# Three stage boundaries of an eight-stage network kernel: where the last addition or copy of a stage stands

## The chip, the cores and the metric

The kernel runs on one core of a Trainium2 chip. The metric is the device time of one execution in microseconds (us). The engines are written as in the profile: PE is TensorE's matmul side and PEld its weight loads, DVE is VectorE, ACT is ScalarE, POOL is GpSimd, SP issues the DMAs. L176 is line 176 of the kernel before.

## The reference, cut to what matters

The input `x` is 32 samples of 256 tokens by 128 channels in float32. Eight layers follow one another, each `x = x + layer(layernorm(x))`:

```python
x = x + spike_attention(layernorm(x))   # 16 heads, binary q and k, sigmoid weights
x = x + fp4_ffn(layernorm(x))           # blocks of 16 rounded to a grid, silu(gate) * up, 352 hidden
x = x + window_attention(layernorm(x))  # windows of 4 tokens, stride 2, 8 heads
x = x + fp4_ffn(layernorm(x))
x = x + hyena(layernorm(x))
x = x + ternary_ffn(layernorm(x))
x = x + gqa(layernorm(x))
x = x + ternary_ffn(layernorm(x))
```

fp4_ffn divides each block of 16 by its largest absolute value over 6, rounds to eight levels, and multiplies back, for the input and for the hidden values. The layernorm has no weights: `(x - mean) / sqrt(var + eps)` over 128 channels.

## The kernel before, in words

The whole `x` stays in the on-chip memory (`core.x`, 128 partitions by 32 samples by two halves by 128 channels). Each layer is a stage: a function that hands every engine its own program, written out by hand in the order of the calls; semaphores carry the dependencies. The first four stages share one block, so that the engines go from one stage into the next without a barrier, each at its own time. An engine executes in order: an instruction that waits holds up all that stands behind it on that engine.

Layernorm is in two parts. `take_stats(k)` (L176, four instructions of DVE for a pair of samples) puts the statistics of pair k into `st` once the pair has its new value. `scales_of` (L188 to L228, 19 small instructions) makes mean, 1/sqrt and shift for a range of samples. At the end of a stage the early scales cover samples 0 to 27 (`B - LATE`, with LATE = 4) and need the statistics of pairs 0 to 13; the late scales cover samples 28 to 31 and are done by DVE at the start of the next stage. The norm itself (`normalise_on`, L168) is on ACT in fp4 and window, one activation for each half of a sample.

Spike ends on PE with `weigh(127)` and `project(31)`; on DVE with the early scales, `output(31)` (L611, the copy that `project(31)` needs), `add(31)` (L233) and the statistics of pair 15.

fp4 works on pairs, 16 cycles. It starts on ACT with `norm(0)`, on DVE with the block maxima (L860), the grid steps (L865), the reciprocal (L869) and the divide (L874). ACT makes the shrunk copy and the absolute value of the quotient (L971, L972). DVE rounds up (L880) and back (L885) and multiplies back (L891); PE turns the result (L1039), ACT copies it (L985), and PE multiplies by the gate and up weights (L1047, L1048). ACT's silu (L990), DVE's product (L856), the same quantising of h, the transposes of h (L1058), their copies (L995, L996) and the down projection (L1069) follow. The down projection accumulates onto `x` in the bank (L1065), so the residual (L1000, ACT) is only a copy of the bank into `x`. In the first fp4 stage ACT ends with `copy_h(15, 1)` and `residual(15)`, and DVE with the early scales and the statistics of pair 15, which wait for that residual. The second fp4 stage (with `scratch`) sends each pair to DRAM and back, and does its statistics afterwards.

Window starts on ACT with a table load for Exp (`load_table`, L163), `norm(0)`, `norm(1)` and `copy_x(0)` (L1233); on PE with the transposes (L1270) and the projections (L1274) of a sample; ACT copies them (L1238, L1241) and DVE forms the products (L1159), which PE sums over heads (L1289). DVE does the late scales before its first products. Window works on 16 pairs; DVE weighs (L1186), POOL joins halves (L1145), PE projects (L1313, L1317), DVE adds (L1195) and takes the statistics. The loop ends, for r = 15, with `add(14)`; the early scales and `add(15)` come behind the loop. `project(15)` on PE waits for `add(14)`, since both use one bank.

Of the kernel before, what the change touches and what calls it, by code (L numbers as in the profile page):

```python
# [39 lines left out]
LATE = 4  # L40
# [27 lines left out]
class Core:  # L68


    def __init__(self, nc, ctx, B, wf, wcols):
# [27 lines left out]
        self.count, self.spent = 0, []  # L99
        self.block = self.block_ctx = self.before = None  # L100

    def open_block(self):
# [4 lines left out]
    def close_block(self):  # L107

        self.block_ctx.close()
        self.block = self.before = None  # L110

    def wait_early_scales(self, eng):
# [418 lines left out]
def spike_attention(core):  # L531
# [4 lines left out]
    with ExitStack() as ctx:  # L536
# [34 lines left out]
        def _(dve):  # L571
# [40 lines left out]

            def add(s):
                reach(dve, y_ps, s + 1)
                dve.wait_ge(biased, s + 1)
                core.add(dve, s, front[:, 0:2 * C]).then_inc(added, 1)

            def stats(k):
                reach(dve, added, 2 * k + 2)
                core.take_stats(dve, k).then_inc(stats_ok, 1)  # L620
# [29 lines left out]
            output(B - 1)  # L650
            add(B - 1)
            stats(n_k - 1)

# [141 lines left out]
def fp4_ffn(core, scratch=None):  # L795
# [5 lines left out]
    with ExitStack() as ctx:  # L801
# [50 lines left out]
        def _(dve):  # L852
# [65 lines left out]
            reach(dve, normed, 1)  # L918
            divide(x_stream, inverses(x_stream, grid_steps(x_stream, block_maxima(x_stream))))
            send_x(0, round_back(x_stream, round_up(x_stream, nth_x(0))))  # L920
            core.wait_stats(dve, B // 2)
# [36 lines left out]
            if scratch is None:  # L958
                early_scales()
            stats(n_k - 1)  # L960
            if scratch is not None:
                early_scales()
# [4 lines left out]
        def _(act):  # L967
# [29 lines left out]

            def residual(k):
                reach(act, y_ps, 2 * k + 2)
# [27 lines left out]
            copy_h(n_k - 1, 1)  # L1027
            residual(n_k - 1)

# [67 lines left out]
def window_attention(core):  # L1097
# [5 lines left out]
    with ExitStack() as ctx:  # L1103
# [45 lines left out]
        def _(dve):  # L1149
# [41 lines left out]

            def add(r):
                reach(dve, y_ps, r + 1)
# [3 lines left out]
                core.take_stats(dve, r).then_inc(stats_ok, 1)  # L1197

            core.wait_stats(dve, B // 2)
            core.scales_of(dve, late, B - LATE, B).then_inc(late_ok, 1)  # L1200
# [3 lines left out]
            for r in range(PAIRS):  # L1204
# [8 lines left out]
                if r % 2 == 1 and ahead:  # L1213
                    softmax(r // 2 + 1)
                if r:
                    add(r - 1)
            reach(dve, stats_ok, PAIRS - LATE // 2)
            core.scales_of(dve, early, 0, B - LATE).then_inc(early_ok, 1)
            add(PAIRS - 1)

        @block.scalar
        def _(act):
# [27 lines left out]
            norm(0)  # L1250
            norm(1)
            act.wait_ge(zeroed, 1)
            for s in range(B):
# [1087 lines left out]
```

## Time and profile before

| | |
|---|---|
| median of 3 runs | 1970.22 us (1966.71 to 1972.82) |
| the profiled execution | 1970.31 us |
| its span in the profile | 1967.9 us |
| PE busy / weight loads | 1622.0 us (82%) / 1099.0 us |
| DVE busy | 1491.6 us (76%) |
| ACT busy | 1148.6 us (58%) |
| POOL busy | 280.3 us (14%) |
| mean granted TensorE clock | 0.938 of full speed |

The profile is of one execution. Times in it run from the start of the span, and 2.4 us of the execution's own time lie around the span. A row in order of time gives start, duration, engine, line, operation, what it writes and reads, how many instructions are merged into the row (x4), and in brackets how long the engine sat idle before it and what released it. A row by stretch gives the stretch, its length, and for each engine in the order PE, PEld, DVE, ACT, POOL the busy time with the number of instructions; then the clock granted to TensorE as a share of 2.4 GHz (1.00 is 2.4 GHz and 0.50 is 1.2 GHz), the busy share of the DMA engines and the GB/s.

### The profile page before, as it was taken

Reading aid. Unit: us, or ns where it says so; the run is one execution under the profiler, and the core shown is the slowest. Engines: PE = TensorE matmul, PEld = TensorE weight load, DVE = VectorE, ACT = ScalarE, POOL = GpSimd, SP = SyncE. Lnnn points to the kernel's source line nnn. Section 1 sums busy time; section 2 is a strip of 40 time slices with the busy share of each in tenths; the row PEclk is TensorE's granted clock in tenths of the full one; section 3 lists DMA queues with packets and bytes.
Section 4 is the critical chain, followed back from the end, with each engine's and each line's share of the span. In section 5 each row is a group of like instructions: output and inputs, shape, how many; then the busy total and the mean of one; then the engine's idle time right before and its main releaser. Section 6 shows DMA issues by size and latency. Waiting matters only on the chain. (4 is left out here: it accounts for less than half of the span.)

```text
span 1967.9 us, 42803 instructions
## 1 busy us (share of the span) xinstructions
PE 1622.0 (82%) x16577; PEld 1099.0 (56%) x16577; DVE 1491.6 (76%) x3304; ACT 1148.6 (58%) x2041; POOL 280.3 (14%) x424
## 2 busy tenths in 40 slices
PE   3999997777777888857777676787989999999889
PEld 2444443455554666645555455445756777777666
DVE  6655555899995888879899777557874888888766
ACT  2888887566654232145566389323873655655487
POOL 2000000100000233300000011440011222222200
PEclk9999998899997999988899799998986999999989
DMA  5000000000000000001011110691000000000011
GB/s 191 2 2 2 2 2 1 1 1 0 0 1 0 1 1 1 1 6 33 30 40 32 53 55 1 205 348 59 0 0 2 2 3 3 3 3 3 2 32 53
DMA packets 60231, 58.07 MB, mean 30 GB/s; under 512 B 1936, under 2 KB 59536, under 8 KB 59792
## 3 DMA queue, kind: packets, MB, share of 16 engines
q1 hardware_dynamic: 60048, 55.52, 8.8%
q8 instruction: 128, 2.10, 0.5%
q14 instruction: 55, 0.45, 0.1%
HBM read 46.73 MB, written 8.78 MB: 28 GB/s over the span
## 5 line engine op out<-in xcount | busy, mean ns | idle before, releaser
L662 ACT ACTIVATE spike_w<-banks 128x1024 f32<-128x1024 f32 x256 | 244.6, 1025 | 42.3 <-PE banks L697 41.2
L1999 ACT ACTIVATE gqa_pr<-banks 128x768 f32<-128x768 f32 x128 | 104.0, 813 | 84.3 <-PE banks L2131 84.3
L1047 PE MATMUL banks<-wguT,fp_xqT 128*128 128x352 f32 x256 | 124.7, 575 | 25.9 <-ACT fp_xqT L985 22.0
L711 PE MATMUL banks<-spike_w,spike_vp 128*32 128x256 f32 x2048 | 137.9, 387 | 3.2 <-ACT spike_w L662 1.4
L1899 POOL TENSOR_TENSOR gqa_pr<-gqa_pr 128x256 f32<-128x256 f32 x128 | 92.9, 726 | 299.2 <-ACT gqa_pr L1999 299.2
L1145 POOL TENSOR_TENSOR window_halves<-window_weighted 128x512 f32<-128x512 f32 x48 | 71.0, 1494 | 384.8 <-DVE window_weighted L1186 384.7
L1926 DVE RECIPROCAL gqa_total<-gqa_total 128x128 f32<-128x128 f32 x128 | 119.9, 941 | 1.5 <-ACT gqa_total L2005 1.5
L176 DVE BATCH_NORM_STATS2 st<-x 128x6 f32<-128x128 f32 (+1 forms) x512 | 110.0, 280 | 12.1 <-DMA x<-scratch 7.5
L1713 DVE SCALAR_TENSOR_TENSOR ternary_hl<-banks,ternary_hr 128x512 fp32r<-128x512 f32 x128 | 82.6, 687 | 43.7 <-ACT ternary_hr L1757 43.2
L1911 DVE TENSOR_REDUCE gqa_nmx<-banks 128x2 f32<-128x256 f32 x128 | 52.1, 407 | 81.4 <-PE banks L2120 81.4
L1048 PE MATMUL banks<-wguT,fp_xqT 128*128 128x352 f32 x256 | 112.4, 525 | 0.0
L1058 PE MATMUL banks<-weights,fp_hq 128*128 128x128 f32 (+1 forms) x384 | 58.7, 293 | 63.3 <-DVE fp_hq L891 48.7
L1069 PEld LDWEIGHTS banks<-wdT,fp_hqT 128*128 128x128 f32 (+1 forms) x768 | 93.3, 195 | 16.4 <-issue 16.4
L990 ACT ACTIVATE fp_sg<-banks 128x704 f32<-128x704 f32 x64 | 48.1, 751 | 83.6 <-PE banks L1048 83.6
L1069 PE MATMUL banks<-wdT,fp_hqT 128*128 128x128 f32 (+1 forms) x768 | 93.1, 278 | 0.0
L1058 PEld LDWEIGHTS banks<-weights,fp_hq 128*128 128x128 f32 (+1 forms) x384 | 46.0, 145 | 80.3 <-DVE fp_hq L891 73.1
L1912 DVE TENSOR_REDUCE gqa_nmx<-banks 128x2 f32<-128x512 f32 x128 | 87.0, 679 | 0.0
L1047 PEld LDWEIGHTS banks<-wguT,fp_xqT 128*128 128x128 f32 x256 | 53.6, 232 | 59.1 <-ACT fp_xqT L985 30.1
L1587 DVE TENSOR_TENSOR hyena_g<-banks,hyena_g 128x128 f32<-128x128 f32 x128 | 49.0, 439 | 48.6 <-PE banks L1560 48.6
L2126 PE MATMUL banks<-gqa_q,gqa_kv 32*128 32x256 f32 x512 | 84.4, 403 | 0.0
L711 PEld LDWEIGHTS banks<-spike_w,spike_vp 128*32 128x32 f32 x2048 | 53.6, 109 | 53.5 <-ACT spike_w L662 23.7
L1757 ACT ACTIVATE ternary_hr<-banks 128x512 fp32r<-128x512 f32 x128 | 70.0, 595 | 22.9 <-PE banks L1803 22.9
(268 smaller groups left out, 4429.6 us busy)
## 6 DMA issues: line engine op xcount, KB each, us to landing
hyena_toep<-filters SPq DMA_DIRECT2D x64, 512.0 KB, 8.8
x<-in_x SPq DMA_DIRECT2D x4, 1024.0 KB, 12.8
scratch<-x SPq DMA_DIRECT2D x16, 256.0 KB, 2.1
x<-scratch SPq DMA_DIRECT2D x16, 256.0 KB, 2.7
out<-x SPq DMA_DIRECT2D x16, 256.0 KB, 2.3
weights<-in_wf SPq DMA_DIRECT2D x1, 1679.0 KB, 8.3
raw_weights<-in_wr SPq DMA_DIRECT2D x1, 1120.0 KB, 13.8
raw_weights<-in_wr SPq DMA_DIRECT2D x1, 995.5 KB, 12.8
```

The costliest lines, as they stand in the source:

```text
L176: last = dve.bn_stats(self.st[:, k * 2 + u, half, :], self.x[:, k * 2 + u, half, :])
L662: act.activation(w[:, u % RING, 2 * half:2 * half + 2, :, :].rearrange("p g m n -> p (g m n)"), banks_of(u, half).rearrange("p a n -> p (a ...
L711: last = pe.matmul(outs[32 * g:32 * g + 32, :], vp[:, s % 2, mh, UNITS * g + j, :], w[:, u % RING, g, mh, :], start=(j == 0 and mh == 0), ...
L1047: pe.matmul(gate[:, half, :], xT_half, core.wguT[:, 0:FFN], start=True, stop=True)
L1048: last = pe.matmul(up[:, half, :], xT_half, core.wguT[:, FFN:2 * FFN], start=True, stop=True)
L1058: last = pe.transpose(out[0:n], hflat[:, half * FFN + f0:half * FFN + f0 + n], ident)
L1069: last = pe.matmul(y[u][:, half * C:(half + 1) * C], hqT[0:n, u, t, half * P:(half + 1) * P], core.wdT[0:n, t, :], start=False, stop=(t == ...
L1899: pool.tensor_tensor(at[:, :, ROW:ROW + P], at[:, :, P:L], at[:, :, L:ROW], ALU.add).then_inc(merged, 1)
L1912: dve.tensor_reduce(nmx[:, n % 2, 1, heads], ps[:, b:b + 2, P:ROW], AX, ALU.max, negate=True).then_inc(maxed, 1)
L1926: last = dve.reciprocal(total[:, n % 2, cols], total[:, n % 2, cols])
L1999: act.activation(pr[:, n % 2, u, :, 0:ROW], Y2, ACT.Exp).then_inc(expd, 1)
L2126: pe.matmul(Y[i][:, 0:L], kv[r, n_p % KV, 0:P], q[r, n_p % KV, t_p, :], start=False, stop=False, skip_group_check=True)
```

## The change

The core keeps two closures, `last_residual` (for ACT) and `last_add` (for DVE). A stage stores its last step there, and the next stage calls it where it wants it; what is left over is run when the block closes.

- Spike to fp4: `add(31)` and the statistics of pair 15 are stored; fp4's DVE program runs them behind its first divide.
- First fp4 stage to window: `residual(15)` is stored, and window's ACT program runs it behind `norm(0)` and `norm(1)`, hence behind the load of the Exp table too. The statistics of pair 15 are stored as well and run first thing in window's DVE program, the place in DVE's order that they had.
- Window to the second fp4 stage: `add(15)` with its statistics is stored and runs behind fp4's first divide. The early scales move in front of `add(14)`.

The second fp4 stage, hyena, ternary and gqa are as they were.

```diff
     def close_block(self):
+        @self.block.scalar
+        def _(act):
+            self.finish_residual(act)
+        @self.block.vector
+        def _(dve):
+            self.finish_add(dve)
         self.block_ctx.close()
+    def finish_residual(self, act):
+        if self.last_residual is not None:
+            self.last_residual(act)
+        self.last_residual = None
+    def finish_add(self, dve):
+        if self.last_add is not None:
+            self.last_add(dve)
+        self.last_add = None
...
 spike, vector
             output(B - 1)
-            add(B - 1)
-            stats(n_k - 1)
+            def last_add(dve):
+                add(B - 1, dve)
+                stats(n_k - 1, dve)
+            core.last_add = last_add
...
 fp4, vector
             divide(x_stream, inverses(x_stream, grid_steps(x_stream, block_maxima(x_stream))))
+            core.finish_add(dve)
             send_x(0, round_back(x_stream, round_up(x_stream, nth_x(0))))
...
             if scratch is None:
                 early_scales()
-            stats(n_k - 1)
-            if scratch is not None:
+                def last_stats(dve):
+                    dve.wait_ge(added, n_k)
+                    core.take_stats(dve, n_k - 1).then_inc(stats_ok, 1)
+                core.last_add = last_stats
+            else:
+                stats(n_k - 1)
                 early_scales()
...
 fp4, scalar
             copy_h(n_k - 1, 1)
-            residual(n_k - 1)
+            if scratch is None:
+                core.last_residual = lambda act: residual(n_k - 1, act)
+            else:
+                residual(n_k - 1)
...
 window, vector
+            core.finish_add(dve)
             core.wait_stats(dve, B // 2)
             core.scales_of(dve, late, B - LATE, B).then_inc(late_ok, 1)
...
+                if r == PAIRS - 1:
+                    reach(dve, stats_ok, PAIRS - LATE // 2)
+                    core.scales_of(dve, early, 0, B - LATE).then_inc(early_ok, 1)
                 if r:
                     add(r - 1)
-            reach(dve, stats_ok, PAIRS - LATE // 2)
-            core.scales_of(dve, early, 0, B - LATE).then_inc(early_ok, 1)
-            add(PAIRS - 1)
+            core.last_add = lambda dve: add(PAIRS - 1, dve)
...
 window, scalar
             norm(0)
             norm(1)
+            core.finish_residual(act)
             act.wait_ge(zeroed, 1)
```

## Rows read from the trace of the kernel before

**Rows 1.** Busy time by stretch: length, then busy of PE, PEld, DVE, ACT, POOL, clock.
```profile
343.20:597.20 254.00, 189.00 (x916) 133.88 (x916) 238.69 (x440) 149.06 (x276) 8.93 (x14) 0.91 0.00 1
```

**Rows 2.** VectorE in order of time, spike to fp4: start, duration, instruction, [idle before].
```profile
328.90 0.42 DVE L233 TENSOR_TENSOR x<-x,banks 128x256 f32<-128x256 f32 x1 [0.80 <-PE banks L720]
...
330.14 0.67 DVE L860 TENSOR_REDUCE fp_x_max<-fp_xn 128x32 f32<-128x512 f32 x1
...
333.36 0.69 DVE L880 SCALAR_TENSOR_TENSOR fp_xn<-fp_xa,fp_xu 128x512 f32<-128x512 f32 x1 [1.22 <-ACT fp_xa L972]
```

**Rows 3.** ScalarE in order of time, spike to fp4.
```profile
326.33 1.65 ACT L168 ACTIVATE fp_xn<-x,shift,rstd 128x128 f32<-128x128 f32 x4
```

**Rows 4.** TensorE in order of time, spike to fp4.
```profile
335.55 1.11 PE L1039 MATMUL banks<-weights,fp_xq 128*128 128x128 f32 x4 [6.70 <-DVE fp_xq L891]
```

**Rows 5.** Busy time and granted clock (PEclk) in a stretch behind that boundary.
```profile
333.00:342.00 9.00, 5.76 (x12) 3.23 (x12) 4.63 (x22) 3.73 (x7) 0.00 (x0) 0.50 0.00 0
```

**Rows 6.** ScalarE in order of time, fp4 to window.
```profile
597.21 0.60 ACT L1000 ACTIVATE x<-banks 128x512 f32<-128x512 f32 x1 [4.19 <-PE banks L1069]
597.83 1.28 ACT L163 ACT_TABLE_LOAD   x1
...
599.23 1.63 ACT L168 ACTIVATE window_xn<-x,shift,rstd 128x128 f32<-128x128 f32 x4
600.77 0.36 ACT L1233 ACTIVATE window_xnT<-banks 128x256 f32<-128x256 f32 x1
```

**Rows 7.** VectorE in order of time, fp4 to window.
```profile
597.84 0.87 DVE L176 BATCH_NORM_STATS2 st<-x 128x6 f32<-128x128 f32 x4 [3.41 <-ACT x L1000]
...
604.35 1.83 DVE L1159 TENSOR_TENSOR window_prod<-window_qk 128x768 f32<-128x768 f32 x2 [2.54 <-ACT window_v L1241]
```

**Rows 8.** TensorE in order of time, fp4 to window.
```profile
600.15 0.44 PE L1270 MATMUL banks<-weights,window_xn 128*128 128x128 f32 x2 [2.97 <-ACT window_xn L168]
601.18 2.23 PE L1274 MATMUL banks<-window_xnT,weights 128*128 128x256 f32 x6 [0.60 <-ACT window_xnT L1233]
604.46 0.66 PE L1270 MATMUL banks<-weights,window_xn 128*128 128x128 f32 x2 [1.05 <-ACT window_v L1241]
605.60 2.93 PE L1274 MATMUL banks<-window_xnT,weights 128*128 128x256 f32 x6 [0.47 <-ACT window_xnT L1233]
...
610.49 1.56 PE L1274 MATMUL banks<-window_xnT,weights 128*128 128x256 f32 x6 [0.47 <-ACT window_xnT L1233]
```

**Rows 9.** VectorE in order of time, window to fp4.
```profile
833.61 3.88 DVE L1186 TENSOR_TENSOR window_weighted<-banks,window_v 128x512 f32<-128x512 f32 x6
839.30 0.69 DVE L1195 TENSOR_TENSOR x<-x,banks 128x512 f32<-128x512 f32 x1 [1.82 <-PE banks L1317]
...
840.81 0.24 DVE L188 TENSOR_TENSOR norm_gap<-st 128x56 f32<-128x56 f32 x1
...
844.72 0.68 DVE L1195 TENSOR_TENSOR x<-x,banks 128x512 f32<-128x512 f32 x1
...
846.51 0.69 DVE L860 TENSOR_REDUCE fp_x_max<-fp_xn 128x32 f32<-128x512 f32 x1 [0.21 <-ACT fp_xn L168]
...
849.75 0.69 DVE L880 SCALAR_TENSOR_TENSOR fp_xn<-fp_xa,fp_xu 128x512 f32<-128x512 f32 x1 [1.22 <-ACT fp_xa L972]
```

**Rows 10.** TensorE in order of time, window to fp4.
```profile
840.13 0.47 PE L1313 MATMUL banks<-biases,windows_of 128*128 128x512 f32 x1 [0.87 <-DVE x L1195]
...
851.95 1.12 PE L1039 MATMUL banks<-weights,fp_xq 128*128 128x128 f32 x4 [8.67 <-DVE fp_xq L891]
```

**Rows 11.** ScalarE's residuals in the second fp4 stage, first and seventh of seven.
```profile
883.13 0.60 ACT L1000 ACTIVATE x<-banks 128x512 f32<-128x512 f32 x1 [0.38 <-PE banks L1069]
...
981.96 0.60 ACT L1000 ACTIVATE x<-banks 128x512 f32<-128x512 f32 x1 [0.39 <-PE banks L1069]
```

**Rows 12.** Busy time and granted clock of two single cycles of that stage.
```profile
965.00:981.80 16.80, 12.44 (x58) 8.70 (x58) 14.77 (x28) 9.61 (x18) 0.00 (x0) 0.90 0.10 31
1012.60:1028.00 15.40, 12.36 (x59) 8.65 (x58) 14.95 (x28) 9.75 (x19) 0.00 (x0) 0.89 0.11 36
```

More of the change, by code:

```diff
@@ L100, in __init__ @@
         self.block = self.block_ctx = self.before = None
+        self.last_residual = self.last_add = None
     def open_block(self):
@@ L611, in output, with add @@
                 dve.tensor_copy(oT[:, s % 2, :], outs).then_inc(o_sb, 1)
-            def add(s):
+            def add(s, dve=dve):
                 reach(dve, y_ps, s + 1)
@@ L616, in add, with stats @@
                 core.add(dve, s, front[:, 0:2 * C]).then_inc(added, 1)
-            def stats(k):
+            def stats(k, dve=dve):
                 reach(dve, added, 2 * k + 2)
@@ L996, in copy_h, with residual @@
                 act.activation(hqT[0:96, u, 2, :], hT[0:96, 1, 0:L], ACT.Copy).then_inc(hT_sb, 1)
-            def residual(k):
+            def residual(k, act=act):
                 reach(act, y_ps, 2 * k + 2)
@@ L1190, in weigh, with add @@
                 last.then_inc(weighed, 1)
-            def add(r):
+            def add(r, dve=dve):
                 reach(dve, y_ps, r + 1)
```

## The prediction, made before the changed kernel ran

> **What bounds the kernel now.** I began with the busy time by stretch. In the first fp4 stage VectorE is busy 238.69 of 254.00 us while TensorE is busy 189.00 of them [rows 1]. A stage runs at its own rhythm once it is filled, and the boundaries between stages are latency: a chain of single instructions that hand over from engine to engine, with the others idle. So the second thing I read was the order in time of each engine around the three boundaries that the change touches: spike to fp4 at 326 to 344 us, fp4 to window at 593 to 610 us, window to fp4 at 833 to 852 us. The reader should look in each for the instruction with which the new stage begins, and for what its engine did just before it. Last I read whole cycles of the fp4 stages, because they show how the time of a cycle moves when nothing in it is changed.
>
> Nothing is computed more or less: no arithmetic instruction is added or removed, and no DMA is moved. What each boundary is worth is how much earlier the first transpose of the new stage reaches TensorE and what comes after it. There is one core and nothing with a due time of its own, so what a boundary saves should reach the end.
>
> **Boundary one, spike to fp4.** VectorE waits 0.80 us for the last projection, adds at 328.90, takes the statistics, and only at 330.14 begins the first block maxima of fp4 [rows 2]. It copied the last output before that and was through with it at 328.90 - 0.80 = 328.10. The norms which the maxima read lie on ScalarE from 326.33 to 327.98 [rows 3], so they are ready. In the new order the maxima start at 328.10: 330.14 - 328.10 = 2.05 us earlier. The addition and statistics now stand between divide and round-up. There VectorE is idle for 1.22 us, waiting for ScalarE's two passes [rows 2]. The moved work takes 330.14 - 328.90 = 1.24 us from its start to the next instruction, and consecutive instructions of VectorE overlap by some 0.1 us in these rows, so it just fits. If that cover were gone, up to 1.24 us would be lost; I take 0. What was late, the quantised x, starts TensorE's transposes at 335.55 after 6.70 us of idleness [rows 4], and those and all behind them come 2.05 us earlier.
>
> Clock here: the granted clock is 0.50 (1.2 GHz) from 333 to 342 us [rows 5], after TensorE had stood idle since 328.85. The idle stretch shrinks from 6.70 to 4.65 us. I take the same slow clock for the same matmuls, which is 0 us more. The other bound is that all of the 5.76 us busy in that row run at 2.4 GHz, half the time, 2.9 us more gain. Nearest to the case is the row itself, so I stay at 0.
>
> **Boundary two, fp4 to window.** ScalarE ends its copy of h at 597.21 - 4.19 = 593.02, waits for the down projection until 597.21, writes the residual, loads the Exp table (1.28 us, to 599.11), and then does the norms (599.23 to 600.86); copy_x(0) starts at 600.77 [rows 6]. In the new order the table load comes at 593.05 and ends at 594.35. The early scales on VectorE are done at 597.84 - 3.41 = 594.43 [rows 7]. The four norms run from about 594.6 to 596.25, inside ScalarE's old wait, with 0.9 us to spare. The residual stays at 597.21 and its successor may start at about 597.7. TensorE ends the projection at 600.15 - 2.97 = 597.18 and transposes at once, 0.44 us, to 597.62 [rows 8]. The copy came 0.18 us behind the transposes before (600.77 against 600.59), so it now starts at 597.80. That is 2.97 us earlier.
>
> The load is the one price on which the Trainium skill and the row differ. In the rows the norms start 0.12 us behind the load's end, and a dummy activation lies even between them [rows 6]. The Trainium skill (ScalarE: Activation LUTs, What ACT_TABLE_LOAD costs) counts 1.28 us and a drain of about 1.38 us for a switch. By that the norms would end at 597.6, the residual would slip by 0.4 us, and the boundary would give an estimated 2.6 us instead of 2.97; the row decides.
>
> VectorE's order does not change here, only the place in the code: statistics at 597.84 and late scales until 604.35 - 2.54 = 601.81 [rows 7]. The first products can't start before that, so they gain 2.5 us, not 2.97. But the path of this start is TensorE and ScalarE passing samples to each other; sum_heads(0) needs the products only after the second sample's projections, and by then they are done. So the DVE bound costs 0.
>
> Clock: the six projections take 2.23 us for the first sample, 2.93 us for the second and 1.56 us in the steady stage [rows 8], so the clock fell in the middle of the first block, after 2.97 us of idleness. That idleness is now gone, and the first block comes 3 us earlier, straight behind the down projection. I take it at 1.56, plus 0.22 us for the second transposes (0.66 against 0.44): 0.9 us more. The second block I leave at 2.93. Bounds: 0 if the clock falls as before, and 0.9 + 1.37 = 2.3 us if it stays. Taken: 2.97 + 0.9 = 3.9 us, between 3.0 and 5.2.
>
> **Boundary three, window to fp4.** The last six weigh operations end at 837.49. Then VectorE waits 1.82 us for the projection of pair 14, adds (839.30), does the early scales from 840.81 on, and adds the last pair at 844.72; fp4's maxima start at 846.51, 0.21 us after VectorE is free, on the norms [rows 9]. New order: the scales come at 837.42 and take 844.72 - 840.81 = 3.91 us, to 841.33, so they lie in the old wait and beyond. Norms and maxima move with the scales, 840.81 - 837.42 = 3.39 us, if VectorE is free: pair 14's addition and statistics take 840.81 - 839.30 = 1.51 us from 841.33, to 842.84, while the maxima come at 846.51 - 3.39 = 843.12. It is free.
>
> The price is on TensorE. The projection of the last pair waits for the addition of pair 14: it starts at 840.13, 0.83 us behind 839.30, and it ended 8.67 us before 851.95, at 843.28, so 3.15 us [rows 9, 10]. With the addition at 841.33 it runs from 842.16 to 845.31. The last addition, now behind the divide, waits for that. The divide would be through at 849.75 - 1.22 - 3.39 = 845.14; the addition starts at 845.33 and, with its statistics, holds VectorE for 1.51 us by the same pair of rows, to 846.84. The round-up was at 849.75, so it gains 2.9 us, not 3.39: the addition put forward costs 0.5 us, and the rest stays. Transposes and gate matmuls follow. Clock: idleness shrinks from 8.67 to about 3.8 us; again I take 0 extra, with up to 2.9 us as at boundary one.
>
> **Sum.** 2.05 + 3.9 + 2.9 = 8.85 us. The profiled execution took 1970.31 us, which is the median of the runs shown (1970.22) within 0.1 us. 1970.3 - 8.85 gives 1961.5 us, 0.45% less. The fall beneath which a measurement of this kernel tells nothing is about 0.3%, 5.9 us; the three runs before lie 6.1 us apart.
>
> **Rivals.** A: the cycle length of fp4 gives part of it back. The cycles are not all alike. From 883.13 to 981.96 six of them take 98.83 us, 16.5 each [rows 11]; a later one takes 15.4 [rows 12]. Two whole cycles at the same mean clock (0.90 and 0.89) and nearly the same busy times take 16.8 and 15.4 us: it matters where in the cycle the slow stretch falls, not how long it is. The change shifts both fp4 stages by 2 to 9 us against that pattern. Each more long cycle costs 1.4 us. Three more leave 8.85 - 4.2 = 4.65 us: 1965.7, within 0.3%. For it: the mechanism is in the rows and explains the spread of the runs, some four such cycles. Against: it draws both ways. The Trainium skill (TensorE: Matmul & The Clock Gate, What's actually happening) says that the gate's timing does not restart with the kernel, which agrees with three executions of one program lying 6.1 us apart; then such cycles would mostly be scatter, and medians see little of them.
>
> B: the same the other way. The long cycles of the second fp4 stage, 98.83 - 6 * 15.4 = 6.4 us in all, vanish, or the clock stays up at the first matmuls of one fp4 stage: 1961.5 - 5 = 1956.5, up to 1955.
>
> C, slower: the first fp4 stage, which has no long run of slow cycles now, falls into it. Beyond 8.85 / 1.4 = 6.3 more long cycles the change is a loss, and with eleven of its sixteen the loss is 11 * 1.4 - 8.85 = 6.5 us: 1976.8. For it: nothing forbids it, and the second stage did six in a row. Against: it fell out again by itself.
>
> D: a boundary does not do what it says. If the window stage's start hung on VectorE, the second would give 2.5 us, and with the clocks as before the sum would be 2.05 + 2.5 + 2.9 = 7.45 us: 1962.9. That is still outside 0.3%, so D needs a second mishap to matter. That the residual, a Copy behind the Exp load, brings a table load of its own is excluded: copy_x(0), a Copy, follows that load without one [rows 6].
>
> **How the numbers follow.** The forecast with D's variant, 1958.5 to 1964.4: 0.67. B, below 1958.5: 0.10. A, 1964.4 to 1976: 0.19. C, above: 0.04. The likeliest is 1961.5. The range 1956.5 to 1967 leaves out C, about a third of A and about a third of B, 0.15 or so in all. Faster by over 0.3% (below 1964.4) 0.77, within 0.3% 0.19, slower 0.04.
>
> **What the profile after would show.** Step one: maxima directly behind the output copy, and add and statistics in the gap before the round-up, which then has less than 0.1 us of idleness. Step two: table load and norms inside ScalarE's wait for the projection, transposes within 0.1 us of its last matmul, and a first block of six in about 1.6 us. Step three: scales directly behind the last weigh, last projection some 2 us later against the weigh than before, and the last addition waiting for it. I would be wrong if the first silu of an fp4 stage, or the third sample of window, did not come earlier by the amounts named, or if the cycles between boundaries changed in number of long ones by more than three.

## The result, and the profile after

The changed kernel takes 1958.98 us (median of 5 runs, 1956.16 to 1960.07) against 1970.22 us before (median of 5, 1966.71 to 1972.82). The ratio is 0.9944 with a 95% interval of 0.9927 to 0.9962: 11.2 us or 0.56% less. Forecast were 1961.5 us and 8.85 us less. The profiled execution took 1960.07 us with a span of 1957.8.

Busy times hardly move: PE 1614.7 us against 1622.0, DVE 1492.2 against 1491.6, ACT 1148.4 against 1148.6, mean clock 0.944 against 0.938. The gain is in pauses and in the clock. Line numbers shift in the changed kernel: L1039 of before (transposes of x) is L1074 there, the gate and up matmuls are L1082 and L1083, the residual L1032, window's copy_x L1270, its transposes L1308, its projections L1312, weigh L1221, addition L1230, last projection L1351 and L1355.

**Boundary one.** Two more rows of VectorE of the kernel before, the copy of the last output and the first product of fp4 (silu(gate) times up):

```profile
327.67 0.42 DVE L611 COPY spike_oT<-banks 128x256 f32<-128x256 f32 x1 [1.95 <-PE banks L711]
...
343.24 0.89 DVE L856 TENSOR_TENSOR fp_h<-fp_sg,banks 128x704 f32<-128x704 f32 x1 [4.78 <-ACT fp_sg L990]
```

VectorE of the changed kernel in order of time, the counterpart of [rows 2]:

```profile
327.30 0.42 DVE L632 COPY spike_oT<-banks 128x256 f32<-128x256 f32 x1 [1.93 <-PE banks L736]
327.65 0.69 DVE L885 TENSOR_REDUCE fp_x_max<-fp_xn 128x32 f32<-128x512 f32 x1
...
329.59 0.41 DVE L254 TENSOR_TENSOR x<-x,banks 128x256 f32<-128x256 f32 x1
...
330.89 0.69 DVE L905 SCALAR_TENSOR_TENSOR fp_xn<-fp_xa,fp_xu 128x512 f32<-128x512 f32 x1
...
339.81 0.89 DVE L881 TENSOR_TENSOR fp_h<-fp_sg,banks 128x704 f32<-128x704 f32 x1 [3.81 <-ACT fp_sg L1022]
```

The maxima stand directly behind the copy of the last output. Addition and statistics fill the gap before the round-up, which shows no idle time in brackets any more. From the copy's start to the round-up it is 3.59 us; before it was 333.36 - 327.67 = 5.69. That is 2.10 us, against 2.05 forecast. TensorE, the counterpart of [rows 4], with its first gate and up matmuls:

```profile
333.08 1.12 PE L1074 MATMUL banks<-weights,fp_xq 128*128 128x128 f32 x4 [4.59 <-DVE fp_xq L916]
334.89 1.54 PE L1082 MATMUL banks<-wguT,fp_xqT 128*128 128x352 f32 x2 [0.69 <-ACT fp_xqT L1017]
...
337.39 1.00 PE L1082 MATMUL banks<-wguT,fp_xqT 128*128 128x352 f32 x2
338.23 0.76 PE L1083 MATMUL banks<-wguT,fp_xqT 128*128 128x352 f32 x2
```

The pause is 4.59 us (6.70 before), and the transposes still need 1.12 us. But the third and fourth pair of matmuls take 1.00 and 0.76 us, where the kernel before has 1.38 for each: the clock is back before they end. Busy time and granted clock of the changed kernel in the two parts of the stretch of [rows 5], which was at 0.50 all through:

```profile
333.00:339.00 6.00, 5.21 (x12) 2.95 (x12) 2.60 (x20) 3.41 (x6) 0.00 (x0) 0.59 0.00 0
339.00:342.00 3.00, 1.16 (x4) 0.87 (x5) 2.19 (x3) 0.76 (x1) 0.00 (x0) 1.00 0.00 0
```

This gives 0.96 us more, so that the first product of fp4 comes 12.51 us behind the copy instead of 15.57. That part is not constant: in the second trace of the same kernel (below) it is 13.44 us, and the clock gives nothing.

**Boundary two.** ScalarE, the counterpart of [rows 6], and TensorE, that of [rows 8]:

```profile
591.85 1.28 ACT L184 ACT_TABLE_LOAD   x1
...
593.28 1.65 ACT L189 ACTIVATE window_xn<-x,shift,rstd 128x128 f32<-128x128 f32 x4
596.00 0.60 ACT L1032 ACTIVATE x<-banks 128x512 f32<-128x512 f32 x1 [1.07 <-PE banks L1104]
596.50 0.38 ACT L1270 ACTIVATE window_xnT<-banks 128x256 f32<-128x256 f32 x1
```

```profile
595.80 0.38 PE L1308 MATMUL banks<-weights,window_xn 128*128 128x128 f32 x2
596.93 1.56 PE L1312 MATMUL banks<-window_xnT,weights 128*128 128x256 f32 x6 [0.74 <-ACT window_xnT L1270]
599.54 0.41 PE L1308 MATMUL banks<-weights,window_xn 128*128 128x128 f32 x2 [1.05 <-ACT window_v L1278]
600.42 1.56 PE L1312 MATMUL banks<-window_xnT,weights 128*128 128x256 f32 x6 [0.47 <-ACT window_xnT L1270]
602.39 1.07 PE L1327 MATMUL banks<-window_prod,weights 128*32 128x256 f32 x16 [0.40 <-DVE window_prod L1194]
```

Table load and norms lie in the wait for the projection, which has 1.07 us left of 4.19. copy_x(0) starts 0.50 us behind the residual; before it was 3.56. TensorE goes from the down projection to the transposes without a pause, and both samples' six projections take 1.56 us, where [rows 8] had 2.23 and 2.93. The last row is the first sum over heads: TensorE waits 0.40 us for VectorE's products. From the last residual to the fourth sample's products it is 610.30 - 596.00 = 14.30 us against 616.50 - 597.21 = 19.29: 4.99 us, where 3.9 were forecast. And it goes on. The first batch's product sums, weight spreads and projections before the first addition of window were partly at the low clock before (the granted clock is 0.50 from 625.9 to 636 us); now that part takes 36.85 us instead of 39.25, another 2.40 us that no term of the sum had. From there to the last six weighs both kernels need the same, 177.85 and 177.86 us.

**Boundary three.** VectorE, the counterpart of [rows 9], and TensorE, that of [rows 10]:

```profile
825.00 3.88 DVE L1221 TENSOR_TENSOR window_weighted<-banks,window_v 128x512 f32<-128x512 f32 x6
828.79 0.25 DVE L209 TENSOR_TENSOR norm_gap<-st 128x56 f32<-128x56 f32 x1
...
829.13 1.33 DVE L211 TENSOR_TENSOR norm_spread<-st 128x56 f32<-128x56 f32 x1
...
833.78 0.68 DVE L1230 TENSOR_TENSOR x<-x,banks 128x512 f32<-128x512 f32 x1
...
835.58 0.69 DVE L885 TENSOR_REDUCE fp_x_max<-fp_xn 128x32 f32<-128x512 f32 x1 [0.21 <-ACT fp_xn L189]
...
840.18 0.69 DVE L1230 TENSOR_TENSOR x<-x,banks 128x512 f32<-128x512 f32 x1 [2.58 <-PE banks L1355]
...
841.69 0.67 DVE L905 SCALAR_TENSOR_TENSOR fp_xn<-fp_xa,fp_xu 128x512 f32<-128x512 f32 x1
```

```profile
827.82 2.84 PE L1355 MATMUL banks<-weights,window_halves 128*128 128x128 f32 x24
834.61 0.77 PE L1351 MATMUL banks<-biases,windows_of 128*128 128x512 f32 x1 [3.96 <-DVE x L1230]
835.17 4.97 PE L1355 MATMUL banks<-weights,window_halves 128*128 128x128 f32 x24
843.87 1.11 PE L1074 MATMUL banks<-weights,fp_xq 128*128 128x128 f32 x4 [3.73 <-DVE fp_xq L916]
```

The scales are where they should be, directly behind the weighs. Two things are not. One of their instructions, at 829.13, takes 1.33 us instead of 0.25. And the last projection takes 4.97 us where the one before it takes 2.84: TensorE had waited 3.96 us, and the granted clock is 0.50 from 833 to 839 us, where it was 1.00 during the last projection of the kernel before. So the last addition waits 2.58 us, and the round-up comes 16.69 us behind the start of the last six weighs, against 16.14 before. The boundary costs 0.55 us in this execution; 2.9 us of gain were forecast.

**The books.** Up to the first product of the second fp4 stage (859.27 us before, 851.19 now) the changed kernel is 8.08 us ahead. Its parts: 0.37 us that it is ahead at the copy of the last spike output already, 3.06 for boundary one with its clock, 0.59 in the first fp4 cycle, minus 2.81 in the cycles of the first fp4 stage, 4.99 and 2.40 for boundary two, minus 0.53 for boundary three. The minus 2.81 is rival A at work: cycles of 16.8 us instead of 15.35, three of them now where one stood before. The remaining 2.0 us of the 10.1 that the spans differ by arise behind the second fp4 stage, where no code differs. Nothing was run to explain them, but from the first product of that stage's last pair to the end of the span the fourteen traces of this document take 864.9 to 872.3 us, with the same code, so 2.0 us is within what this part varies by.

### The profile page after: what moved, and what is told of

The parts are those of the page before. It is cut to its first block and busy times, and to the rows that moved or that the text cites. A ratio compares the mean times of both kernels' runs of the same rounds, so it can differ in the third digit from the quotient of the medians.

```text
span 1957.8 us, 42803 instructions
## 1 busy us (share of the span) xinstructions
PE 1614.7 (82%) x16577; PEld 1095.5 (56%) x16577; DVE 1492.2 (76%) x3304; ACT 1148.4 (59%) x2041; POOL 280.4 (14%) x424
## 3 DMA queue, kind: packets, MB, share of 16 engines
HBM read 46.73 MB, written 8.78 MB: 28 GB/s over the span
## 5 line engine op out<-in xcount | busy, mean ns | idle before, releaser
L1082 PE MATMUL banks<-wguT,fp_xqT 128*128 128x352 f32 x256 | 124.6, 575 | 25.8 <-ACT fp_xqT L1017 22.0
L1083 PE MATMUL banks<-wguT,fp_xqT 128*128 128x352 f32 x256 | 112.4, 525 | 0.0
L1082 PEld LDWEIGHTS banks<-wguT,fp_xqT 128*128 128x128 f32 x256 | 53.9, 234 | 58.9 <-ACT fp_xqT L1017 30.1
```

Source lines behind the costliest of these rows:

```text
L1082: pe.matmul(gate[:, half, :], xT_half, core.wguT[:, 0:FFN], start=True, stop=True)
L1083: last = pe.matmul(up[:, half, :], xT_half, core.wguT[:, FFN:2 * FFN], start=True, stop=True)
```

## The experiments

All kernels were timed beside the kernel before. The runs of the kernel before range over 11 to 13 us (1961.96 to 1973.39 in the first set, 29 runs, median 1967.88; medians 1966.40 and 1966.90 in the other two), so times are compared within a set or as ratios, and where a fraction of a us matters I measure distances in the trace between two marked instructions. One distance is used for boundary three: from the end of the last weigh to fp4's first transposes. Before the change it is 851.95 - 837.49 = 14.46 us; in the changed kernel 14.99 in this trace.

**Each boundary alone.** Theory: latencies that add up. Rival: drift of the clock pattern.

```diff
 e1: boundaries two and three undone
-                core.last_residual = lambda act: residual(n_k - 1, act)
+                residual(n_k - 1)
...
-                if r == PAIRS - 1:
-                    reach(dve, stats_ok, PAIRS - LATE // 2)
-                    core.scales_of(dve, early, 0, B - LATE).then_inc(early_ok, 1)
                 if r:
                     add(r - 1)
-            core.last_add = lambda dve: add(PAIRS - 1, dve)
+            reach(dve, stats_ok, PAIRS - LATE // 2)
+            core.scales_of(dve, early, 0, B - LATE).then_inc(early_ok, 1)
+            add(PAIRS - 1)
 e2: one and three undone; one by
-            core.last_add = last_add
+            last_add(dve)
 e3: one and two undone
```

> The first boundary alone: spike's last addition behind fp4's first divide, everything else in the order of before. Theory (each boundary is a latency that adds up, read in the trace at its own place): from the copy of the last output (L611 of before) to the round-up (L880) 5.69 us become 3.59, a saving of 2.1 us, as in the trace after; the time falls by 2 to 3 us, clock included. Rival (the whole gain is drift of the TensorE clock pattern): the distance is the same and the time moves by less than 1 us or by any amount. In total: 1967 to 1968 us by the theory.

> The second boundary alone: the residual behind the two norms of window. Theory: copy_x(0) comes directly behind the residual, 0.5 us instead of 3.56 us behind its start, and because TensorE has no pause the clock stays at 2.4 GHz for the first samples; from the residual's start to the fourth sample's products 19.3 us before become 14.3; with the batch behind it (2.4 us between there and the first addition of window) the boundary gives 5 to 7.5 us: 1963 to 1965 us. Rival (order alone, clock as before): 3 us, 1967 us.

> The third boundary alone: the early scales one addition forward and the last addition behind the divide. Theory from the trace after: the last projection starts later and at half the clock, so the six last weigh operations and fp4's first round-up are 16.7 us apart instead of 16.14: no gain, 1970 to 1971 us. Rival, my prediction's step: 2.9 us earlier, 1967.3 us.

Measured, in one set: boundary one 1965.35 us, ratio 0.9989 (0.9977 to 1.0); boundary two 1962.25, ratio 0.9964 (0.9950 to 0.9978); boundary three 1968.94, ratio 0.9998 (0.9982 to 1.0013). The product of the ratios is 0.9951, the whole change 0.9944. So boundary two carries most of it, boundary one some 2 us (its interval just touches 1), and boundary three nothing that can be measured. The distances agree: 3.59 us to the round-up with boundary one alone, 14.30 us from the residual to the fourth products with two alone, 14.24 at boundary three with three alone, where the last projection again runs at the low clock (4.47 us). With two alone the 36.85 us up to the first addition are there as well. e1 and e3, which leave boundary two as it was, show 18.34 and 18.33 us there, not 19.29: the one place varies by 1 us between executions. Against these two the new order gains 4.0 us there, not 4.99.

**The scales back.** The change with the early scales behind the addition of pair 14 again.

> The whole change, with the early scales of window back behind the addition of pair 14; the last addition stays behind the divide. Theory: that addition was hidden behind the norms anyway, so from the last six weighs to the round-up it is 16.14 to 16.5 us as before, and the whole is as fast as the change: 1958 to 1960 us. Rival: if the scales forward are worth the 2.9 us that I predicted, this is 2.9 us slower than the change: 1962 us.

1955.86 us, ratio 0.993 (0.9914 to 0.9946), in the set of e1 to e3, which doesn't hold the change itself. By its ratio it is as fast as the whole change or a little faster (0.9944, overlapping intervals), and under the 1958 to 1960 us that I expected. That it would be 2.9 us slower is out. The distance came out otherwise: 19.36 us from the first weigh to the round-up, not 16.14 to 16.5. The profiled execution, the slowest of six with 1962.73 us, fell into another clock pattern. TensorE of this kernel:

```profile
825.60 2.08 PE L1342 MATMUL banks<-window_attn,window_head_rows 64*128 64x256 f32 x8 [1.56 <-DVE window_weighted L1221]
...
828.20 4.65 PE L1354 MATMUL banks<-weights,window_halves 128*128 128x128 f32 x24
...
845.72 1.11 PE L1074 MATMUL banks<-weights,fp_xq 128*128 128x128 f32 x4 [8.85 <-DVE fp_xq L916]
```

Here the projection of pair 14 takes 4.65 us instead of 2.84. With the scales behind that addition everything waits for it: 16.7 us from the last weigh to the transposes. So with the scales in their old place this boundary takes 14.46 us or 16.7 us, by the clock of that execution.

**The change again, with three others.** The second set begins with the changed kernel itself.

> The changed kernel itself, once more, beside the other kernels of this call, so that they can be compared on one chip. About 1959 us; 16.0 to 16.7 us from the first of window's last six weigh operations to fp4's first round-up at the third boundary.

1955.74 us (1954.82 to 1961.25), ratio 0.9942 (0.9920 to 0.9963), and 14.24 us at boundary three, last projection 4.47 us. The 0.9944 is repeated.

```diff
 e5: the stored addition one place later
-            core.finish_add(dve)
             send_x(0, round_back(x_stream, round_up(x_stream, nth_x(0))))
+            core.finish_add(dve)
```

> The changed kernel with the stored last addition one place later: behind fp4's first multiply-back instead of behind its first divide. Theory (at the third boundary the addition, waiting for the late projection, holds up the round-up, and that alone eats what the early scales won): the round-up comes 13.8 to 14.0 us behind the first of the last six weighs instead of 16.7, TensorE's transposes 16.0 us behind it instead of 18.9, and the time falls by 2.5 to 3 us against the changed kernel. At the first boundary nothing changes. Rival (the projection itself blocks TensorE, so the transposes can't come earlier): less than 1 us.

1953.05 us (1950.90 to 1955.44), ratio 0.9923 (0.9903 to 0.9944). The median is 2.7 us under that of the change in the same set, as expected, though the intervals of the ratios overlap. VectorE and TensorE of this kernel at boundary three:

```profile
838.48 0.69 DVE L905 SCALAR_TENSOR_TENSOR fp_xn<-fp_xa,fp_xu 128x512 f32<-128x512 f32 x1 [1.22 <-ACT fp_xa L1004]
...
839.93 0.69 DVE L916 SCALAR_TENSOR_TENSOR fp_xq<-fp_xn,fp_x_max 128x512 f32<-128x512 f32 x1
840.54 0.68 DVE L1230 TENSOR_TENSOR x<-x,banks 128x512 f32<-128x512 f32 x1
```

```profile
834.27 0.47 PE L1351 MATMUL banks<-biases,windows_of 128*128 128x512 f32 x1 [1.90 <-DVE x L1230]
834.58 4.46 PE L1355 MATMUL banks<-weights,window_halves 128*128 128x128 f32 x24
840.67 0.66 PE L1074 MATMUL banks<-weights,fp_xq 128*128 128x128 f32 x4 [1.63 <-DVE fp_xq L916]
```

The round-up at 838.48 waits only for ScalarE, although the projection runs until 839.04 and still at the low clock. The transposes come 12.15 us behind the last weigh, 2.1 us sooner than in the change's second trace and 2.8 sooner than in its first. From the first weigh I had expected 13.8 to 14.0 us to the round-up and 16.0 to the transposes; it is 14.78 and 16.97, because the last two weighs waited 1.07 us for TensorE here. The last kernel below (e11) has the same code at this boundary and no such wait, and its trace gives 13.80 and 16.00 us, 12.13 behind the last weigh. The rival, that the projection itself blocks the transposes, is out: TensorE waits 1.63 us for the quantised x.

**The last projection kept warm.** Four idle matmuls before it.

```diff
+            for _ in range(4):
+                pe.matmul(dots, ident, core.x[:, 0:2, :, :].rearrange("p u h c -> p (u h c)"), start=True, stop=True)
             project(PAIRS - 1)
```

> The changed kernel with four idle matmuls (128x128 by 128x512, result overwritten later) in TensorE's pause ahead of the last projection of window. They add work and take no result away. Theory (the clock falls in the 3.96 us pause and the 24 matmuls then take 5.0 us instead of 2.84): projection back to 2.84 us, round-up 2 us earlier, 1957 us. Rival (the lateness comes from the addition of pair 14 alone): projection as long as in the change, no gain or a loss.

1955.99 us, ratio 0.9937 (0.9915 to 0.9959): no gain against the change's 1955.74. TensorE (the idle matmuls are L1384):

```profile
834.01 3.60 PE L1384 MATMUL banks<-x,weights 128*128 128x512 f32 x8
837.05 0.79 PE L1351 MATMUL banks<-biases,windows_of 128*128 128x512 f32 x1
837.68 2.84 PE L1355 MATMUL banks<-weights,window_halves 128*128 128x128 f32 x24
844.25 1.11 PE L1074 MATMUL banks<-weights,fp_xq 128*128 128x128 f32 x4 [3.73 <-DVE fp_xq L916]
```

The projection is back to 2.84 us. The trace to hold beside it is e5's, whose projection of pair 14 is just as slow (4.66 us): there a pause of 1.90 us is left open and the last projection takes 4.46 us, here the pause is filled and the clock stays up. The other traces fall in line. With a pause of 0.87 or 0.94 us the last projection takes 2.84 us (seven traces, the kernel before among them), with 1.90 us 4.46 (e5), with 3.95 to 4.34 us 4.47 to 4.97 (five, the change twice), and with the pause filled 2.84. So it is the open pause behind which the projection runs slow. But the idle matmuls, begun late because the projection of pair 14 ran at the low clock in this execution, end at 837.6, 1.7 us after the addition of pair 14 was done (835.22 + 0.68), and the gain is spent on them. The mechanism is confirmed, but the 2 us that I had expected from it did not come.

**The scales cut in two.** Variances ahead of the addition of pair 14, the rest behind it, the stored addition behind the multiply-back.

```diff
...
                 if r == PAIRS - 1:
                     reach(dve, stats_ok, PAIRS - LATE // 2)
-                    core.scales_of(dve, early, 0, B - LATE).then_inc(early_ok, 1)
-                if r:
+                    early.link(dve, core.variances(dve, early, 0, B - LATE))
+                    plus(r - 1)
+                    core.scales_rest(dve, early, 0, B - LATE).then_inc(early_ok, 1)
+                    pair_stats(r - 1)
+                elif r:
                     add(r - 1)
```

> The early scales at the third boundary cut in two: the eight instructions of the variances ahead of the addition of pair 14, the rest behind it and its statistics last; the stored addition behind the first multiply-back. Theory: the addition of pair 14 comes about 6.3 us behind the first of the last six weighs (5.7 before the change, 8.8 in it), TensorE's pause stays under 2 us, its clock at 2.4 GHz, and the transposes come 16.2 us behind, 2.6 us earlier than in the change: 1956 us. Rival: the same as the addition behind the multiply-back with the scales whole, within 0.5 us.

1955.29 us, ratio 0.9934 (0.9912 to 0.9955): not better than the scales whole. The last projection is at 2.84 us, as forecast, but the projection of pair 14 was at the low clock (4.67 us), the addition came only at 832.88 after a wait of 1.72 us, and the transposes 14.42 us behind the last weigh, where e5 has 12.15. The forecast of 16.2 us from the first weigh missed by 3 us (19.24). With the addition of pair 14 ahead of part of the scales, that part waits for TensorE, and at the low clock the wait is long. In an execution with a fast projection of pair 14 this kernel may do better; none was traced.

**The long instruction.** One wait more before the scales.

```diff
                 if r == PAIRS - 1:
+                    reach(dve, joined, 3 * PAIRS)
                     reach(dve, stats_ok, PAIRS - LATE // 2)
```

> The changed kernel with one wait more: window's early scales also wait until GpSimd has joined the last halves. Theory (the third instruction of the scales is held up while GpSimd's last join runs): the instruction at L211 takes 0.25 us instead of 1.33, the scales as a whole begin about 1.5 us later and need 3.9 us instead of 5.0. Rival (the 1.33 us is something else, code or memory of its own): it stays at 1.3 us. One look, the time says nothing.

VectorE of this kernel:

```profile
828.72 0.26 DVE L209 TENSOR_TENSOR norm_gap<-st 128x56 f32<-128x56 f32 x1 [1.38 <-POOL window_halves L1180]
...
829.07 0.25 DVE L211 TENSOR_TENSOR norm_spread<-st 128x56 f32<-128x56 f32 x1
...
832.63 0.68 DVE L1230 TENSOR_TENSOR x<-x,banks 128x512 f32<-128x512 f32 x1
```

The kernel was run once (1953.75 us), for its trace. The same instruction takes 0.25 us. In the changed kernel GpSimd's last joins ran from 826.35 to 830.35 and the held instruction ended at 830.46; before the change the joins ended at 838.84, ahead of the scales at 840.81. So the 1.1 us is GpSimd's: the price of moving the scales under its work. The two scales instructions ahead of the held one, of the same kind, took 0.25 us each in the changed kernel (the second starts within 0.01 us of the join), and the join beside them took 1.39 us instead of 1.27 in this run. By the Trainium skill (SBUF — State Buffer, SBUF: two separate sides) an instruction of VectorE with two operands in this memory and one of GpSimd that reads it exclude each other, and the one that starts first holds the other up for its whole length; the trace agrees, 1.33 us against 0.25. Waiting is no cure: the scales begin 1.46 us later and take 3.91 us instead of 4.99, so that the addition of pair 14 comes 9.16 us behind the first of the last six weighs instead of 8.78.

**The second boundary's clock by itself.** The kernel before, with three idle matmuls in its 2.97 us pause.

```diff
+            for _ in range(3):
+                pe.matmul(dots, ident, core.x[:, 0:2, :, :].rearrange("p u h c -> p (u h c)"), start=True, stop=True)
             for s in range(4):
                 front(s)
```

> The kernel before, its order untouched, with three idle matmuls (result overwritten later) in TensorE's 2.97 us pause between the first fp4 stage and window. Theory (half of what the second boundary gives is the clock, which no longer falls for want of a pause): the first two samples' six projections take 1.56 us, and from the last residual to the fourth products it is 17.0 to 17.3 us instead of 18.3 to 19.3, with 36.9 us instead of 39.25 from there to the first addition; 2 to 4.5 us faster than before. Rival (all of the 5 us comes from the order): 18.3 to 19.3 and 39.25 as before.

1959.74 us against 1966.90, ratio 0.9964 (0.9948 to 0.998): as much as the order of the second boundary brings (0.9964 too), without moving anything. TensorE:

```profile
592.59 3.56 PE L1069 MATMUL banks<-wdT,fp_hqT 128*128 128x128 f32 x24
595.99 2.74 PE L1322 MATMUL banks<-x,weights 128*128 128x512 f32 x6
599.12 0.44 PE L1270 MATMUL banks<-weights,window_xn 128*128 128x128 f32 x2 [0.39 <-ACT window_xn L168]
600.16 1.56 PE L1274 MATMUL banks<-window_xnT,weights 128*128 128x256 f32 x6 [0.60 <-ACT window_xnT L1233]
...
603.66 1.56 PE L1274 MATMUL banks<-window_xnT,weights 128*128 128x256 f32 x6 [0.47 <-ACT window_xnT L1233]
```

Both blocks of projections take 1.56 us. From the residual to the fourth products it is 16.97 us, and 37.25 us from there, instead of 19.29 and 39.25. That is 2.3 and 2.0 us by the clock alone (1.4 and 2.0 against the 18.33 us of e1 and e3); moving the norms gives 4.99 and 2.40. So of the 7.4 us of boundary two some 4.3 can be had by the clock, or 3.4 of 6.4. The order adds about 3: e9 and the change differ by 16.97 - 14.30 and 37.25 - 36.85, together 3.07 us. The 7.2 us between the medians is more than the 3.4 to 4.3 us that the trace shows at the boundary, and its interval (3.9 to 10.2 us) holds the upper figure only just. This trace also has one long cycle in the second fp4 stage where the one before has five, which is another 5.5 us; whether the idle matmuls bring that about or chance does, no run here tells.

**The scales back, the addition behind the multiply-back.**

> The stored addition behind the first multiply-back, but the early scales of window back behind the addition of pair 14. Tells what the scales forward are worth once the addition is out of the way. Theory: from the end of the last weigh to fp4's transposes 14.4 us as before the change, or 16.8 us where the clock is low for the projection of pair 14, against 12.2 us with the scales forward: 2 to 3 us slower than that, 1956 us. Rival (the scales forward are worth nothing): the same, 1953 us.

1955.85 us, ratio 0.9941 (0.9922 to 0.9959). 14.45 us from the last weigh to the transposes, with the clock high at the projection of pair 14. Only both together, the scales forward and the addition out of the way, shorten the boundary: 12.15 us in e5, 12.13 in e11. Each alone leaves it at 14.2 to 15.0. In time this is 2.8 us between medians of two sets (1955.85 and 1953.05), with overlapping intervals.

**A warm start of the first fp4 stage,** on top of e5.

```diff
+            if scratch is None:
+                for _ in range(5):
+                    pe.matmul(ps[:, 4, :], ident, core.x[:, 0:2, :, :].rearrange("p u h c -> p (u h c)"),
+                              start=True, stop=True)
             turn_x(0)
```

> The stored addition behind the first multiply-back, and five idle matmuls in TensorE's pause of 4.6 us before the first transposes of the first fp4 stage. Theory (the first gate matmuls run at 1.2 GHz because of that pause): the first eight gate and up matmuls take 2.6 us instead of 4.1 to 5.1, from the last output copy to the first product 10.5 us instead of 12.5 to 13.4; about 2 us faster than without them. Rival (idle matmuls delay the transposes or change only later cycles): no gain, 1953 us or more.

1951.16 us (1947.71 to 1952.97), ratio 0.9910 (0.9890 to 0.9930). TensorE:

```profile
328.79 4.46 PE L1110 MATMUL banks<-x,weights 128*128 128x512 f32 x10
333.54 0.66 PE L1074 MATMUL banks<-weights,fp_xq 128*128 128x128 f32 x4 [0.29 <-DVE fp_xq L916]
334.88 0.86 PE L1082 MATMUL banks<-wguT,fp_xqT 128*128 128x352 f32 x2 [0.69 <-ACT fp_xqT L1017]
...
336.76 0.76 PE L1083 MATMUL banks<-wguT,fp_xqT 128*128 128x352 f32 x2
```

The first gate and up matmuls take 2.6 us instead of 5.0 before and 4.1 in the change; the first product comes 10.70 us behind the copy of the last output instead of 12.5 to 13.4 in the kernels that have the same order without them. But the lead does not last in this trace. The first fp4 stage has four long cycles here and one in e5, and its last residual comes 267.18 us behind the copy of the last output, against 266.47 in e5. In time e11 is 1.9 us under e5 (1951.16 and 1953.05, in two sets, with overlapping intervals), so a gain from the warm start alone is not shown. e11 has the lowest median of the study, 15.7 us under the kernel before, and by the ratios 0.34% faster than the change, whose interval it still touches (its upper end 0.9930, the change's lower end 0.9927).

## Why the prediction held, point by point

**Boundary one, 2.05 us:** measured 2.10, and 2.1 in every trace: copy to round-up is 5.68 or 5.69 us in the old order and 3.58 or 3.59 in the new. The moved work fits into the gap as worked out. The clock term, taken as 0, was 0.96 us in this execution, inside its bound of 2.9, and 0.03 in the second trace of the change. From the copy to the first product it is 14.58 to 15.58 us in four traces with the old order, on average 15.26, and 12.51 to 13.44 in nine with the new one and no idle matmuls, on average 13.00. The average gain is 2.27 us, so a clock term of 0 was nearly right on average, and most of the 0.96 belongs to this one execution.

**Boundary two, 3.9 us:** the order's 2.97 us is right. That the products on VectorE cost nothing is not quite: they start at 600.51, directly behind the late scales, and TensorE waits 0.40 us for them. The load cost what the row said, not what the Trainium skill (ScalarE: Activation LUTs, What ACT_TABLE_LOAD costs) counts: 593.28 less 591.85 is 1.43 us from load to norms, the dummy activation included, and the early scales, which the norms need too, end only at 593.25. The term that was too small is the clock. Up to the fourth sample I had 0.9 us for it, with the second block of projections left slow; it was 2.0 against the trace before and 1.1 against e1 and e3. The first batch behind it I did not follow at all, and there it was another 2.4, against all three of these traces. That is about half of what the change brings at this boundary, and e9 shows it by itself.

**Boundary three, 2.9 us:** this step failed. The chain was right: scales forward, addition of pair 14 behind them, last projection behind it, last addition waiting, round-up held up by it. Two prices in it were wrong. I gave the projection its old 3.15 us although its pause grew, by my own times from 0.87 to 2.9 us and in the trace to 3.96, and looked for the clock only behind the boundary; at the low clock it took 5.5 us. And I laid the scales beside GpSimd's joins at their old 3.91 us; they took 5.0, so that the addition of pair 14 came 8.8 us behind the first of the last six weighs and not 7.7. The last addition waited 2.58 us for the projection where I had 0.2. Measured to the round-up: minus 0.55 and plus 0.2 us in the two traces of the change, ratio 0.9998 alone. So my own sign of being wrong came about: the product behind the first silu of the second fp4 stage did not come earlier (26.19 us behind the first of the last six weighs, 25.66 before). The scales forward may pay where the projection of pair 14 falls on the low clock: 13.9 us in e6 against 16.7 in e4, though e6 has the idle matmuls as well, so that is no clean comparison.

**Sum.** 8.85 us forecast, 11.2 measured, 10.1 between the two traces. A boundary that gave nothing is more than made up by 3.5 us of clock that I had left out at boundary two and 1 at boundary one. The total was right partly because two errors of opposite sign met, and that was luck. Rival A (more long cycles) happened in the trace, minus 2.8 us, and did not decide. Nor is it a rule: from the copy of the last output to the last residual of the first fp4 stage it is 268.8 to 274.8 us in the four traces with the old order and 266.5 to 269.1 in the nine with the new one. Rival D, that a boundary does not do what it says, came true for the third and not for the second, which it named; there only 0.40 us of it occurred. C did not occur in any of fourteen traces: the most long cycles of the first fp4 stage were four.

## What to carry to other kernels

When work is moved across a pause of TensorE, price the pause as well as the work: a pause that grows can slow the matmuls behind it (2.84 us became 4.97), and one that closes can speed up those of the next 50 us. Moving a step forward on one engine is worth nothing if the step displaced by it feeds another engine, and the result of that comes back into the same path; put the displaced step's last consumer out of the path too. And an order read from one execution is a sample: check a boundary in several traces before its distance is called a constant.

## What the runs showed of the hardware that I had not expected

Idle matmuls can be worth their place. Three, in a pause of 2.97 us, made a kernel with nothing else changed 0.36% faster. Four, where the pause was shorter than thought, gained nothing, and five in front of the first fp4 stage brought the first product 1.8 to 2.7 us forward, and no lead was left at the end of that stage.

One VectorE instruction of 0.25 us was held for 1.33 us by a GpSimd addition, in every trace that had them side by side (the change twice, e3, e5, e6, e7, e11: 1.33 or 1.34 us), and was 0.25 us in the one with a wait between (e8).

The fp4 stages have one to five long cycles each, 1.0 to 1.6 us longer than the others, in identical code: fourteen traces show one to four in the first stage, and one, four or five in the second. The Trainium skill says of the clock gate that its timing does not restart with the kernel (TensorE: Matmul & The Clock Gate, What's actually happening); the 29 runs of the unchanged kernel that lie 11.4 us apart are in keeping with it. That the long cycles are what makes them differ is not shown.
